# Routing steps moved to other places, and scatters issued one after another's landing

### What does this kernel compute?

```python
x = x + attn_a(layernorm(x))
x = x + ffn(layernorm(x))
x = x + attn_b(layernorm(x))
x = x + ffn(layernorm(x))

def ffn(x):                                  # N = 4096 tokens, E = 8, K = 2, C = 384
    logits = xf @ w_router
    gate, eidx = top_k(softmax(logits), K)
    gate = gate / sum(gate)
    ohf = one_hot(eidx).reshape(N * K, E)
    posk = sum((cumsum(ohf, axis=0) - 1) * ohf, axis=-1)
    keep = posk < C                          # a place in the expert's table, or none
    expert_in = zeros((E, C, D)).at[e_flat, p_flat].add(contrib)
    h = relu(expert_in @ w1 + b1)
    expert_out = h @ w2 + b2
    return sum(expert_out[e_flat, p_flat] * (gate * keep), axis=K)
```

### Which lines change?

The routing of DVE is cut into smaller functions. In attention B their double steps change (the statistics and moments both at 19, the choice of experts at 25, the running counts at 27, the use of the counts at 28, the addresses at 29), the layer norm of b + 1 moves from 10, 11, 12 to 11 and 13, ACT's small exponential from the start to the end of its step, and the scatter behind the power of b + 1. In the last batch of attention A the routing of B - 2 is done earlier (chunks 13, 15, 18, 25). Inside the attentions GpSimd waits after each scatter for its landing; the last ones of each attention are still issued together. TensorE waits for the router's weights only ahead of the first logits.

```diff
     def logits(self, pe, b, out, free):
         wait(pe, self.step, b, self.TURNED)
+        pe.wait_ge(self.w_in, 16)
...
-    def scatter(self, pool, b):
+    def scatter(self, pool, b, apart):
         wait(pool, self.copied, b, 1)
         wait(pool, self.step, b, self.SLOTS)
         pool.sem_inc(self.g["passed_pool"], 1)
...
                     self.rows[:, k, t, :], None, bounds_check=N_SLOT - 1, oob_is_err=False).then_inc(self.scattered.sem, 16)
-        wait(pool, self.scattered, b, 16 * TOPK * TB)
+                if apart or (k, t) == (TOPK - 1, TB - 1):
+                    wait(pool, self.scattered, b, 16 * (k * TB + t + 1))
+                    pool.sem_inc(self.g["passed_pool"], 1)
         pool.sem_inc(self.rows_free.sem, 1)
...
-        TURN_AT, LOGITS_AT, EXP_AT, COUNTS_AT = 23, 25, 28, 31
+        ROUTE_MORE = dict(turn=23, logits=25, exps=28, counts=31)
+        ROUTE_LAST = dict(turn=13, logits=15, exps=18, counts=25)
...
                 if before:
-                    r.scatter(pool, b - 1)
+                    r.scatter(pool, b - 1, True)
...
             for b in (B - 2, B - 1):
                 r.inverse_std(pool, b)
                 r.copy_rows(pool, b)
-                r.scatter(pool, b)
+                r.scatter(pool, b, False)
...
+            def last_batch(b):
+                take(b - 1, 3)
+                finish(b - 1, 3)
+                wait(dve, res_done, b - 1, GROUPS)
+                r.norm_stats(dve, b - 1)
+                r.norm_moments(dve, b - 1)
+                take(b, 0)
+                r.norm_rows(dve, b - 1)
+                finish(b, 0)
+                r.copy_turned(dve, b - 1, turned)
+                take(b, 1)
+                r.shift(dve, b - 1, logits)
+                finish(b, 1)
+                r.select(dve, b - 1)
+                r.locate(dve, b - 1, counts)
+                take(b, 2)
+                finish(b, 2)
+
...
-        ROUTE = dict(stats=19, moments=20, rows=21, turn=(22, 1), copy=22, logits=(24, 1), shift=24,
-                     exps=25, select=25, counts=(26, 1), locate=26)
-        R_STEPS = range(19, 27)
+        ROUTE = dict(stats=19, rows=21, turn=(22, 1), copy=22, logits=(24, 1), shift=24,
+                     exps=25, pick=25, runs=27, counts=(28, 1), take=28, address=29)
+        R_STEPS = range(19, 30)
...
                     r.copy_rows(pool, b - 1)
-                    r.scatter(pool, b - 1)
                 if more:
                     norm_pool(nc, pool, g, ln, lnb, b + 1)
+                if before:
+                    r.scatter(pool, b - 1, True)
...
             pe.wait_ge(g["wb"]["loaded"], 16 * (4 + HEADS))
-            pe.wait_ge(r.w_in, 16)
...
-                if d == ROUTE["select"]:
-                    r.select(dve, b)
-                if d == ROUTE["locate"]:
-                    r.locate(dve, b, tiles(counts))
+                if d == ROUTE["pick"]:
+                    for k in range(TOPK):
+                        r.pick(dve, b, k)
+                if d == ROUTE["runs"]:
+                    r.run_counts(dve, b)
+                    r.weigh(dve, b)
+                if d == ROUTE["take"]:
+                    r.take_counts(dve, b, tiles(counts))
+                if d == ROUTE["address"]:
+                    r.address(dve, b)
...
-                    if more and d == 10:
+                    if more and d == 11:
                         norm_stats(b + 1)
-                    if more and d == 11:
                         norm_moments(b + 1)
-                    if more and d == 12:
+                    if more and d == 13:
                         norm_rows(b + 1)
```

More of the change, by code:

```diff
@@ L231, in shift, with pick @@
         V.tensor_tensor(self.shifted[:, :, :], logits, self.per_tile(self.top[:, :]), ALU.subtract).then_inc(self.step.sem, 1)
-    def select(self, dve, b):
+    def pick(self, dve, b, k):
         V, step = self.nc.vector, self.step
[L235 to L251, removed]
@@ new lines, in pick @@
+        values, at = ((self.ex, self.FIRST), (self.ex2, self.SECOND))[k]
+        if k == 0:
+            wait(dve, self.ex_ready, b, 1)
+        V.tensor_reduce(self.m[:, k, :], values[:, :, :], AX.X, ALU.max).then_inc(step.sem, 1)
+        wait(dve, step, b, at)
+        V.tensor_tensor(self.eq[:, :, :], values[:, :, :], self.per_tile(self.m[:, k, :]), ALU.is_equal).then_inc(step.sem, 1)
+        wait(dve, step, b, at + 1)
+        V.tensor_tensor(self.rank[:, :, :], self.eq[:, :, :], self.per_expert(self.rev[:, :]), ALU.mult).then_inc(step.sem, 1)
@@ new lines, in pick @@
+        wait(dve, step, b, at + 2)
+        V.tensor_reduce(self.wm[:, :], self.rank[:, :, :], AX.X, ALU.max).then_inc(step.sem, 1)
+        wait(dve, step, b, at + 3)
+        V.tensor_tensor(self.oh[:, k, :, :], self.per_expert(self.rev[:, :]), self.per_tile(self.wm[:, :]),
+                        ALU.is_equal).then_inc(step.sem, 1)
+        wait(dve, step, b, at + 4)
+        if k == 0:
+            V.scalar_tensor_tensor(out=self.ex2[:, :, :], in0=self.oh[:, 0, :, :], scalar=-2.0, in1=self.ex[:, :, :],
+                                   op0=ALU.mult, op1=ALU.add).then_inc(step.sem, 1)
+            wait(dve, step, b, at + 5)
@@ L252, in select, with run_counts @@
+    def run_counts(self, dve, b):
+        V, step = self.nc.vector, self.step
         V.tensor_tensor(self.chosen[:, :, :], self.oh[:, 0, :, :], self.oh[:, 1, :, :], ALU.add).then_inc(step.sem, 1)
@@ L256, in select, with weigh @@
             V.tensor_tensor(self.before[:, t + 1, :], self.before[:, t, :], self.chosen[:, t, :], ALU.add).then_inc(step.sem, 1)
-    def locate(self, dve, b, counts):
+    def select(self, dve, b):
+        for k in range(TOPK):
+            self.pick(dve, b, k)
+        self.run_counts(dve, b)
+    def weigh(self, dve, b):
         V, step = self.nc.vector, self.step
@@ L267, in locate, with take_counts @@
                       self.token_no[:, bass.ds(b * TB, TB), 0].unsqueeze(1).to_broadcast([P, TOPK, TB])).then_inc(step.sem, 1)
+    def take_counts(self, dve, b, counts):
+        V, step = self.nc.vector, self.step
         wait(dve, self.count_ps, b, 1)
@@ L270, in locate, with address @@
         V.tensor_tensor(self.place[:, :, :], counts, self.per_expert(self.base[:, :]), ALU.add).then_inc(step.sem, 1)
+    def address(self, dve, b):
+        V, step = self.nc.vector, self.step
         wait(dve, step, b, self.PLACE)
@@ L279, in locate @@
         V.tensor_copy(self.slot[:, :, :], self.addr[:, :, :]).then_inc(step.sem, 1)
+    def locate(self, dve, b, counts):
+        self.weigh(dve, b)
+        self.take_counts(dve, b, counts)
+        self.address(dve, b)
     def turn(self, pe, b, turned, free):
@@ L610, in attend @@
             def attend(b, before, more):
+                at = ROUTE_MORE if more else ROUTE_LAST
                 for c in range(NCH):
@@ L623, in attend @@
                         square(b + 1)
-                    if before and c == EXP_AT:
+                    if before and c == at["exps"]:
                         r.exps(act, b - 1)
@@ L730, in _, with batch @@
             counts = aux_ps[:, S + TB * E_N:S + 2 * TB * E_N].rearrange("p (t e) -> p t e", e=E_N)
-            def batch(b, before, more):
-                if more:
-                    prepare(b + 1, 0)
+            def batch(b, before):
+                prepare(b + 1, 0)
                 if before:
                     take(b - 1, 3)
-                if more:
-                    prepare(b + 1, 1)
+                prepare(b + 1, 1)
                 if before:
@@ L742, in batch @@
                     r.norm_stats(dve, b - 1)
-                if more:
-                    prepare(b + 1, 2)
+                prepare(b + 1, 2)
                 if before:
@@ L747, in batch @@
                 take(b, 0)
-                if more:
-                    prepare(b + 1, 3)
+                prepare(b + 1, 3)
                 finish(b, 0)
@@ L753, in batch @@
                 take(b, 1)
-                if more:
-                    prepare(b + 1, 4)
+                prepare(b + 1, 4)
                 finish(b, 1)
@@ L773, in _ @@
             dve.wait_ge(ln_rstd, 2)
-            batch(0, False, True)
+            batch(0, False)
             for b in range(1, B - 1):
-                batch(b, True, True)
-            batch(B - 1, True, False)
+                batch(b, True)
+            last_batch(B - 1)
             take(B - 1, 3)
@@ L887, in attend @@
                             prepare(b + 1, AT_PE.index(c))
-                        if before and c == TURN_AT:
+                        if before and c == at["turn"]:
                             r.turn(pe, b - 1, turned, lambda: wait(pe, rest_ready, 0, b + 2) if more else None)
-                        if before and c == LOGITS_AT:
+                        if before and c == at["logits"]:
                             r.logits(pe, b - 1, logits, lambda: None)
-                        if before and c == COUNTS_AT:
```

(14 more changed lines are left out.)

### What does the profiler show before the change?

The page is one execution under the profiler, slowest core; times in us unless marked ns, Lnnn a source line. Parts: engine busy times, 40 slices in busy tenths (PEclk is TensorE's granted clock), DMA queues, the critical chain, the costliest instruction groups (busy, mean ns, idle before and its releaser), DMA issues. The chain is left out here.

```text
span 1716.7 us, 23821 instructions
## 1 busy us (share of the span) xinstructions
PE 1435.4 (84%) x7735; PEld 712.4 (41%) x7735; DVE 887.0 (52%) x2700; ACT 936.5 (55%) x1844; POOL 269.1 (16%) x277
## 2 busy tenths in 40 slices
PE   2388889887547199999999999999999999999374
PEld 1123333331225034454454554544554554554253
DVE  2445555552301056657667557567567576476211
ACT  0277777776313066656666656566566566566031
POOL 4101222222224300001002002002002002001235
PEclk9699999999769599999999999999999999999687
DMA  3345555557066300001001000000000000000062
GB/s 69 80 96 132 116 116 111 106 101 135 7 177 202 63 14 20 19 14 36 22 16 37 18 26 31 20 19 21 20 26 14 20 26 20 14 26 20 13 148 25
DMA packets 83145, 94.11 MB, mean 55 GB/s; under 512 B 19934, under 2 KB 60845, under 8 KB 83024
## 3 DMA queue, kind: packets, MB, share of 16 engines
q1 hardware_dynamic: 72016, 86.21, 20.2%
q0 software_dynamic: 11008, 6.39, 2.7%
HBM read 61.75 MB, written 36.09 MB: 57 GB/s over the span
## 5 line engine op out<-in xcount | busy, mean ns | idle before, releaser
L1422 DVE CUSTOM_DVE_ANT_0 biased<-s_ps,bias 128x512 f32<-128x512 f32 x512 | 332.6, 688 | 70.6 <-PE s_ps L1232 51.7
L1351 ACT ACTIVATE probs_b<-biased,low 128x512 f32<-128x512 f32 x512 | 362.7, 711 | 11.3 <-DVE low L1422 11.1
L620 ACT ACTIVATE probs_a<-score_ps,gbound 128x1024 f32<-128x1024 f32 x256 | 268.4, 1114 | 125.8 <-PE score_ps L836 125.7
L1343 ACT ACTIVATE pT<-p_ps 128x512 f32<-128x512 f32 x256 | 152.1, 594 | 298.5 <-PE p_ps L1243 297.3
L1243 PEld LDWEIGHTS p_ps<-ident,probs_b 128*128 128x128 f32 x2048 | 227.3, 141 | 179.0 <-issue 122.2
L1243 PE MATMUL p_ps<-ident,probs_b 128*128 128x128 f32 x2048 | 279.2, 278 | 14.8 <-DVE pT L1430 10.7
L1232 PE MATMUL s_ps<-kT,qT 64*128 64x512 f32 x1024 | 257.9, 620 | 1.4 <-ACT kT L1337 1.4
L1257 PE MATMUL o_psb<-pT,v_b 128*64 128x512 f32 x1024 | 233.8, 598 | 0.0
L1430 DVE COPY pT<-p_ps 128x512 f32<-128x512 f32 x256 | 176.3, 689 | 53.5 <-PE p_ps L1243 53.2
L330 POOL DMA_INDIRECT slots<-rows_r,slot_r x128 | 125.9, 984 | 362.6 <-DVE slot_r L279 324.9
L836 PE MATMUL score_ps<-q_stack,k_stack 128*128 128x512 bf16 x512 | 143.7, 391 | 33.2 <-DMA q_stack<-q_parts 22.3
(11 more groups left out here) (148 smaller groups left out, 1339.2 us busy)
## 6 DMA issues: line engine op xcount, KB each, us to landing
inv_row<-inv_rows SPq DMA_DIRECT2D x128, 128.0 KB
k_stack<-k_parts SPq DMA_DIRECT2D x96, 96.0 KB
q_stack<-q_parts SPq DMA_DIRECT2D x96, 96.0 KB
bias_skew<-bias_rows SPq DMA_DIRECT2D x8, 1024.0 KB, 12.4
w_f<-in_w SPq DMA_DIRECT2D x32, 256.0 KB, 5.6
bias<-bias_skew SPq DMA_DIRECT2D x16, 448.0 KB, 12.1
q_parts<-parts SPq DMA_DIRECT2D x40, 128.0 KB, 2.4
inv_rows<-inv_turned SPq DMA_DIRECT2D x256, 1.0 KB
```

The costliest lines, as they stand in the source:

```text
L620: nc.scalar.activation(probs[q % 2][:, c % 4, :], score_ps[c % 2][:, :], ACT.Exp, bias=gbound[:, :]).then_inc(p_ready.sem, 1)
L1343: nc.scalar.activation(pT[t % TB][0][:, :], p_ps[0][:, :], ACT.Copy).then_inc(pT_ready[0].sem, 1)
L1351: nc.scalar.activation(probs[n % 2][:, s, i, :], biased[k % 2][s][:, :], ACT.Exp, bias=low[n % 2][:, s, i:i + 1], scale=-1.0, accum_out=su ...
L1422: nc.vector.tensor_tensor_reduce(out=biased[k % 2][s][:, :], in0=s_ps[k % 2][s][:, :], in1=bias[:, h, off:off + S], scale=1.0, scalar=3.0e ...
```

### How long did it take before?

| what | value |
|---|---|
| time, median of 3 runs | 1719.28 us (1717.23 to 1719.78) |
| profiled execution: its time, its span | 1718.46 us, 1716.7 us |
| granted TensorE clock, mean of the span | 0.940 |
| PE, DVE, ACT, POOL busy in the span | 84%, 52%, 55%, 16% |
| PE busy in 100 to 560 us (most of attention A, and experts) | 356.2 us of 460 |
| PE busy in 690 to 1600 us (attention B) | 894.3 us of 910, clock 1.00 |
| DMA engines' mean busy share in 354 to 370 us, hardware queue | 81.0% |
| first normed rows of attention B (xn_b) written by | 590.04 us (588.92 + 1.12) |

### What was predicted before the run?

It took attention B as bound by a PE busy nearly throughout, and attention A's power and rows as delayed by scatters ahead on GpSimd's queue. Sum: 35 + 15 - 5 - 5 = +40 us, 1719.3 to about 1759 us, range 1718 to 1800.

### What happened to the run time?

Change in run time: +4.2%.

The changed kernel takes 1793.58 us (median of 8 runs, 1788.2 to 1794.87), the kernel before 1720.75 us in runs beside it: the ratio is 1.0417, 95% interval 1.0398 to 1.0436. It is 72.8 us slower.

A forecast was written before the change was run, and what follows sets the result against it.

The forecast's parts named there:

- The main cause: Attention A: scatters each held for its landing delay GpSimd's power, so DVE's routed rows come some 9 us late.
- The size of one batch: Attention A: with 2 us of slack, late rows cost 7 us a batch, five times: 35 us.
- the landing beside the block clears: Attention A: 8.4 us for each scatter beside the clears, two or three scatters counted in the first 12 us.
- The quiet ones: Attention A: scatters with quiet queues land in 2.3 us, with 0.3 us between them: 2.6 us each.
- the 2 us of slack: Attention A: slack taken off the some 9 us by which rows_r come late, leaving 7 us a batch.
- 25 us lost: Last batch of attention A: PE meets the turn at chunk 13 instead of 23 and waits for the same gate.
- 10 given back by earlier routing: Last batch of attention A: part of the 8.57 us wait for the last power and some 4 us of routing.
- no longer waiting for the router's weights at the start: Start of attention B: first transposes no longer wait for the router's weights, worth 5 us.
- the new places of DVE's routing steps: Attention B: routing moved to the ends of odd double steps wins 0.7 us in each of seven batches, 5 us.
- the strongest way to the other side: Lone scatters land fast beside clears, slack absorbs late rows: about 1705 us; faster by over 0.2% had chance 0.15.

### Why was the prediction right in its cause, and short in its size?

**The main cause, as forecast.** The prediction said that in attention A each scatter, held for the landing of the one in front, would delay the power behind them (the small GpSimd operation that DVE needs before it writes the routed rows of the next batch), and through DVE's order the whole batch. With that one part undone the changed kernel took 1704.1 instead of 1793.6 us; with that part alone put into the kernel before, it took 1812.7 instead of 1720.1 us; and with the scatters still held one by one, but rows and slots held twice and the power run first, it took 1704.3 us. The loss is the wait of DVE for a power that stands behind eight landings; no other part of the change has a share in it that these runs show.

**The size of one batch was too small.** Forecast were 7 us for each of five batches, 35 us. Measured, the six powers behind held scatters came 17.9, 33.1, 49.0, 63.9, 75.5 and 88.1 us later than before: after five batches 75.5 us, not 35, which is the whole miss in attention A. The term that was mis-sized is the landing beside the block clears (a 1 MB copy of bias rows and a 195 KB clear on SyncE's queue). The forecast took the 8.4 us from issue to landing of the kernel before and counted two or three scatters in the first 12 us. But 8.4 us was the median of eight in flight; the first of them took 11.7. In the changed kernel too it was one scatter that filled that time (11.7 us to the next, in the batch from 353.94 on). The quiet ones took 2.9 to 3.1 us from start to start rather than the 2.6 taken. Eight made 31.9 us in that batch, where the forecast had about 27, and 34.6 in the first one (168.37 to 203.00). Against the same batches before, that is 17 to 19 us more in each of the first five, where the forecast had 12. DVE's slack in front of its rows took off 1.3 to 4.7 us of that. Of the 2 us of slack that the forecast took off behind them, little existed: in the batch from 353.94 on DVE waited 13.76 us, the PE 12.80, and the batch grew by 12.8.

The Trainium skill, page "DMA: Bandwidth & Descriptors", section "Anatomy of one DMA — SWDGE (gpsimd) path", gives a DMA issued from GpSimd a fixed cost of about 2.0 us. The trace agrees where the queues are quiet: a median of 2.1 us from issue to landing in 365 to 386 us. Beside the clears it was over 10 us, and there the measurement decides.

**The last batch.** Forecast were 25 us lost, since the PE meets the turn (its transposes of the routed rows) at chunk 13 instead of 23, and 10 given back by earlier routing. The PE did wait 30.05 us there. But in the kernel before DVE had already waited 12.81 us for the same power, and the delay rose by 12.6 us there (75.5 to 88.1). Nor is chunk 13 the reason: in the kernel before with only A's scatters held one by one, where the turn stays at chunk 23, the same power added 12.0 us. Of the 10 us there came 0.5: the delay of the very last power is 87.6 us. DVE's wait for that power fell from 8.57 to 1.17 us, yet the PE, having stood at chunk 13, had more chunks left than before. With the scatters together again, the stretch from this power to the last one was 36.9 us in one profiled execution and, with B's scatters together too, 34.6 in another, where the kernel before had 34.8. So the net of the last batch, 12.1 us against a forecast of 15, came near by luck: both its terms were off.

**Attention B.** Forecast: 5 us for no longer waiting for the router's weights at the start, and 5 for the new places of DVE's routing steps. Measured: 4.7 and 9.5. The PE's waits for DVE, 1.5 us of a batch, vanished whole, where half was expected; a batch went from 124.2 to 122.8 us. With the scatters of B together as well the stage took 999.9 us, the same, so scatters apart have no part in it. Which of the moved steps has made the gain is open.

**The sum.** Forecast 40 us (50 in A, 10 back in B); measured 72.8 (in the traces 87.5 up to the first power of B, 14.2 back in B: 4.7 and 9.5). 1793.58 us lies inside the range of 1718 to 1800, near its upper end; the strongest way to the other side, that lone scatters land fast beside the clears and late rows are absorbed by slack, fails on both counts.

### What carries over to other kernels?

Before a wait is put into a queue, ask what stands behind it in that queue, and when another engine needs that: here 30 to 38 us of scattering one by one in each of six batches, on an engine that is 15% busy, cost no time beside scatters issued together once the next power and the buffer's release were taken out from behind it, and 89 us in all with them. Price a transfer in the traffic of its own moment, and one that is held alone by the first of a group, not by the group's median. And where a step is moved earlier, look at which wait it will meet there. The Trainium skill, page "DMA: Bandwidth & Descriptors", section "Rules for kernel authors", advises to issue a DMA early and wait on its semaphore late, so that its fixed cost overlaps; the runs with the scatters together, or with the waits moved behind the power, agree, by 89 us.

### What did the runs show that was not expected?

Being alone is not what makes the first scatter slow. From issue to landing it took 10.4 to 12.1 us in the six batches of the changed kernel, and 11.0 to 12.4 us in the same six of the kernel before, where seven more were issued right behind it. The first of a batch, before (issued at 354.68) and after (at 353.94), with the median us to landing last:

```profile
slots<-rows_r,slot_r POOLq DMA_INDIRECT x1, 11.7
...
slots<-rows_r,slot_r POOLq DMA_INDIRECT x1, 10.8
```

Issued together, the eight overlap: the power behind them ran 13.5 to 16.9 us after the first began in five batches, and 23.1 us in the sixth. Held one by one, each adds its own landing. In the first five batches of the changed kernel the first landed as the block clears and the store of x_mid ended. In the sixth, where these transfers ran on to about 495, the second scatter waited 10.22 us and the third again 10.86. With rows and slots held twice, where the scatters were issued later in that traffic, the first took 6.7 to 8.1 us in five batches and 16.6 in the last. What sets this time was not tried.

The long waits came with a lower clock of the PE for a short while. Busy time of each engine in three stretches around the PE's wait of 12.80 us, which ended at 388.74 (us, PE, PEld, DVE, ACT and POOL busy with their instructions, granted clock, DMA share, GB/s), of the kernel after:

```profile
366.00:374.00 8.00, 7.62 (x49) 2.72 (x50) 6.69 (x19) 6.84 (x7) 2.51 (x3) 1.00 0.01 0
...
388.70:392.70 4.00, 3.96 (x16) 1.50 (x16) 3.90 (x4) 1.96 (x2) 0.40 (x2) 0.57 0.00 0
393.00:401.00 8.00, 7.19 (x49) 2.69 (x47) 2.29 (x7) 6.36 (x6) 0.29 (x1) 1.00 0.49 133
```

Granted was 1.00 (2.4 GHz) before the wait, 0.57 after it, near the lower level of 1.2 GHz, and 1.00 again from 393. Four score matmuls took 1.91 us there instead of 1.03. It may be a part of why a batch grew by almost as much as DVE waited; that was not tried by itself. The PE's busy time rose by 7 us (356.2 in 100 to 560 us before, 363.1 in 100 to 677.6 us after), a small part of the loss.
